# Grouped and GELU experts: the sorting inverted by one-hot products, rows gathered block by block instead of scattered and read back

**Profile.** How to read it: one execution, slowest core, us unless ns; L and a number is a source line. 1 busy time by engine, 2 the same in 40 slices (tenths; PEclk the granted TensorE clock), 3 DMA queues, 4 the chain that set the end, 5 groups by cost and what they waited for, 6 DMA issues and landing times. The chain is left out here.

```text
span 2419.1 us, 31517 instructions
## 1 busy us (share of the span) xinstructions
PE 2001.4 (83%) x10068; PEld 1437.2 (59%) x10088; DVE 1442.8 (60%) x2432; ACT 1033.5 (43%) x2293; POOL 1181.2 (49%) x947
## 2 busy tenths in 40 slices
PE   7794639957999999999987879789996899917996
PEld 5583327735555655655643648655674677707995
DVE  6587114454999999999998565621244266541222
ACT  3213113316788888888884353311221133301220
POOL 1300655542899899899896551050143155242221
PEclk9895769968999999999999889789897999858997
DMA  7003123350111111111110000310122000151112
GB/s 292 12 1 88 66 75 109 96 153 36 36 53 47 43 53 41 49 53 36 54 54 18 28 13 1 93 53 1 52 68 83 12 1 1 30 173 49 39 38 85
DMA packets 76348, 138.34 MB, mean 57 GB/s; under 512 B 13761, under 2 KB 63136, under 8 KB 71261
## 3 DMA queue, kind: packets, MB, share of 16 engines
q1 hardware_dynamic: 62110, 110.81, 15.4%
q0 software_dynamic: 14080, 25.53, 3.1%
HBM read 93.04 MB, written 46.30 MB: 58 GB/s over the span
## 5 line engine op out<-in xcount | busy, mean ns | idle before, releaser
L2031 POOL TENSOR_TENSOR mamba_seen<-mamba_state,mamba_c_all 128x774 f32<-128x774 f32 x256 | 440.5, 1738 | 85.7 <-DVE mamba_state L2328 82.1
L2328 DVE TENSOR_TENSOR_SCAN mamba_state<-mamba_decay,mamba_inject_ps 128x774 f32<-128x774 f32 x256 | 450.0, 1758 | 1.9 <-ACT mamba_decay L2237 1.9
L2111 PE MATMUL mamba_y_ps<-mamba_seen,bimamba_ident 128*128 128x387 f32 x1024 | 376.3, 489 | 1.6 <-POOL mamba_seen L2031 1.5
L2237 ACT ACTIVATE mamba_decay<-mamba_dt,mamba_A 128x256 f32<-128x256 f32 x768 | 329.6, 499 | 10.6 <-DVE mamba_state L2328 9.0
L2314 DVE TENSOR_TENSOR mamba_inject_ps<-mamba_dtu,mamba_b_ps 128x774 f32<-128x774 f32 x256 | 248.0, 969 | 23.1 <-PE mamba_b_ps L2097 13.9
L2111 PEld LDWEIGHTS mamba_y_ps<-mamba_seen,bimamba_ident 128*128 128x128 f32 x1024 | 176.7, 192 | 86.6 <-POOL mamba_seen L2031 3.9
L3192 POOL TENSOR_TENSOR collab_keys<-collab_k_all,collab_mixing 108x1548 f32<-108x1548 f32 (+1 forms) x32 | 89.8, 2826 | 111.8 <-PE collab_s_ps L3479 58.5
L1571 POOL DMA_INDIRECT geluexp_z<-geluexp_mlp_sent_rows,geluexp_mlp_rows x40 | 53.0, 1325 | 151.1 <-DVE geluexp_mlp_sent_rows L1668 142.9
L2097 PE MATMUL mamba_b_ps<-mamba_parts,bimamba_sel 128*128 128x258 bf16 x256 | 71.9, 281 | 62.1 <-DVE mamba_inject_ps L2314 58.6
L1596 PE MATMUL geluexp_mlp_hid_ps<-geluexp_mlp_xt,geluexp_mlp_held 96*128 96x128 f32 x960 | 115.7, 278 | 0.0
L1342 POOL DMA_INDIRECT grouped_z<-grouped_mlp_sent_rows,grouped_mlp_rows x80 | 77.8, 972 | 77.3 <-DVE grouped_mlp_sent_rows L1468 58.4
(11 more groups left out here) (776 smaller groups left out, 4621.5 us busy)
## 6 DMA issues: line engine op xcount, KB each, us to landing
mamba_c_all<-mamba_c SPq DMA_DIRECT2D x32, 1032.0 KB, 5.5
grouped_xs<-embed_empty SPq DMA_DIRECT2D x1, 7760.0 KB
grouped_mlp_rows<-grouped_xs SPq DMA_DIRECT2D x20, 388.0 KB
grouped_x_tok<-grouped_z SPq DMA_DIRECT2D x16, 384.0 KB, 6.4
geluexp_up<-in_geluexp_up SPq DMA_DIRECT2D x1, 4608.0 KB, 26.2
geluexp_down<-in_geluexp_down SPq DMA_DIRECT2D x1, 4608.0 KB, 36.9
shared_xs<-embed_empty SPq DMA_DIRECT2D x1, 3880.0 KB
geluexp_xs<-embed_empty SPq DMA_DIRECT2D x1, 3880.0 KB
```

The source lines that it names most:

```text
L2031: pool.tensor_tensor(seen[:, s % SEEN_BUFS].rearrange("p (c n) -> p c n", c=IC), state[:, s % STATE_BUFS].rearrange("p (c n) -> p c n", c=IC),
L2111: mm = pe.matmul(y_ps[:, i, 0:PART], ident[:], seen[:, s % SEEN_BUFS, i * PART:(i + 1) * PART], start=False, stop=(n == STATES - 1))
L2237: ins = act.activation(decay[:, buf, c, :, a:b], by_item(dt[:, t % 2])[:, c, :, a:b], ACT.Exp, scale=A[:, back(t), c, n:n + 1])
L2328: dve.tensor_tensor_scan(flat[0], flat[1], flat[2], 0.0, ALU.mult, ALU.add).then_inc(sem["scanned"], 1)
```

**Starting point.**

| quantity | value |
|---|---|
| time, median of 3 runs | 2419.18 us (2417.32 to 2423.06) |
| the profiled execution's own time, and its span | 2420.87 us, 2419.1 us |
| busy share PE, DVE, POOL, ACT | 83%, 60%, 49%, 43% |
| mean granted clock of TensorE | 0.897 of full speed |
| DMA, mean over the span | 57 GB/s, 138.34 MB in all |
| filling the three sorted buffers with empty rows | 7760, 3880 and 3880 KB, at the very start |
| expert blocks | 80 grouped, 40 shared, 40 GELU |

**Reference program.**

```python
# layer 0, cut
scores = jax.nn.softmax(xt @ gate_w + gate_b, axis=-1)
...                                        # best 4 of 8 groups, then best 4 experts
w = jnp.take_along_axis(orig_scores, idx, axis=1) * SCALE
w_full = jnp.zeros((T, E), xt.dtype).at[jnp.arange(T)[:, None], idx].add(w)
up = jax.nn.silu(jnp.einsum('td,edh->teh', xt, Wu) + bu)
gt = jnp.einsum('td,edh->teh', xt, Wg) + bg
y = jnp.einsum('teh,ehd->td', up * gt * w_full[:, :, None], Wd) + w_full @ bd
sh = jax.nn.silu(xt @ sWu + sbu) * (xt @ sWg + sbg)
y = y + sh @ sWd + sbd

# layer 3, cut
weights, sel = jax.lax.top_k(jax.nn.softmax(x @ router_w.T), 2)
ys = gelu(x[token] @ w1[expert]) @ w2[expert]      # for each chosen pair
out = zeros.at[token].add(ys * weights)
```

**Patch.** In the grouped and the GELU stage the sorted buffer goes. The normalised tokens are stored once in their own order (`stored`), by 9 plain transfers during `route`. Each pair's place is split into a block number and a spot in the block. For each chunk and choice, POOL and DVE build a one-hot row of 128 spots, and DVE builds rows over the blocks that hold, at the pair's block, its number (counted from 1) and its weight. PE multiplies the two and sums over all chunks and choices in one bank, so that each spot of each block shows which pair lies there, and its weight; places that stay zero are empty. DVE turns this into a source row, a target row and a weight for each spot. POOL then gathers each block's 128 rows from `stored` with one indirect transfer: the first 40 (grouped) or 16 (GELU) at once, the others one by one beside the sends. In the grouped stage this stands ahead of and beside the shared MLP, in the GELU stage in the block of the experts. ACT no longer copies each token k times. At the start of the kernel only the buffer of the shared experts is filled. The same steps in `expert_blocks` and `ungated_blocks` are shown once.

```diff
-                for name, experts, k in ROUTED:
+                for name, experts, k in SCATTERED:
...
-                sp.wait_ge(sem["emptied"], 16 * len(ROUTED))
+                sp.wait_ge(sem["emptied"], 16 * len(SCATTERED))
...
+                if inverse:
+                    for j, (c0, cn) in enumerate(TPAIRS):
+                        n = chunk_rows(c0)
+                        sp.wait_ge(normed, j + 1)
+                        sp.dma_start(inverse["stored"][c0 * BLK:c0 * BLK + cn * n, :].rearrange("(c p) f -> p c f", p=n),
+                                     x_tok[0:n, c0:c0 + cn, 0, 0:D]).then_inc(inverse["x_stored"], 16)
...
-                pool.iota(x_tok[:, :, :, D:D + 1].bitcast(mybir.dt.int32), pattern=[[BLK, TC], [T, k], [0, 1]], base=0,
-                          channel_multiplier=1).then_inc(consts, 1)
+                if inverse:
+                    pool.iota(inverse["ids"][:], pattern=[[T, k], [BLK, TC]], base=1, channel_multiplier=1,
+                              allow_small_or_imprecise_dtypes=True).then_inc(consts, 1)
+                else:
+                    pool.iota(x_tok[:, :, :, D:D + 1].bitcast(mybir.dt.int32), pattern=[[BLK, TC], [T, k], [0, 1]], base=0,
+                              channel_multiplier=1).then_inc(consts, 1)
...
+                if inverse:
+                    pool.iota(inverse["blocks"][:], pattern=[[1, NB]], base=0, channel_multiplier=0,
+                              allow_small_or_imprecise_dtypes=True).then_inc(inverse["counted"], 1)
+                    pool.iota(inverse["spots"][:], pattern=[[1, BLK]], base=0, channel_multiplier=0,
+                              allow_small_or_imprecise_dtypes=True).then_inc(inverse["counted"], 1)
...
-                    for i in range(1, k):
+                    for i in range(1, 1 if inverse else k):
                         act.activation(x_tok[0:n, c0:c0 + cn, i, 0:D], x_tok[0:n, c0:c0 + cn, 0, 0:D], ACT.Copy)
...
-                link(dve.tensor_copy(x_tok[:, :, :, D + 1].rearrange("p c j -> p j c"), pick[:, 0:k]))
+                if not inverse:
+                    link(dve.tensor_copy(x_tok[:, :, :, D + 1].rearrange("p c j -> p j c"), pick[:, 0:k]))
...
-                link(dve.tensor_copy(pos[:], pos_f[:]))
+                if inverse:
+                    link(dve.tensor_scalar(inverse["block"][:], pos_f[:], 1 / BLK, 1 / 256 - 0.5, ALU.mult, ALU.add))
+                    link(dve.tensor_scalar(inverse["block"][:], inverse["block"][:], ROUND, ROUND, ALU.add, ALU.subtract))
+                    link(dve.scalar_tensor_tensor(out=inverse["spot"][:], in0=inverse["block"][:], scalar=-float(BLK),
+                                                  in1=pos_f[:], op0=ALU.mult, op1=ALU.add))
+                else:
+                    link(dve.tensor_copy(pos[:], pos_f[:]))
...
+
+
+HOT = 3
+ON_POOL = {2: 1, 4: 3}
+
+
+def inverse_tiles(nc, st, dram, name, E, k, ring, x_tok):
+
+    NB = slots_of(E, k)
+    return dict(k=k, NB=NB, G=ring, stored=dram[name + "_stored"],
+                ids=st.sb("ids", [BLK, k, TC]), block=st.sb("block", [BLK, k, TC]), spot=st.sb("spot", [BLK, k, TC]),
+                spots=st.sb("spots", [BLK, BLK]), blocks=st.sb("block_row", [BLK, NB]),
+                hot=st.sb("hot", [BLK, HOT, k, BLK]), values=st.sb("values", [BLK, HOT, k, 2, NB]),
+                gone=st.sb("gone", [BLK, NB]), row=st.sb("row", [BLK, NB]), over=st.sb("over", [BLK, k - 1, NB]),
+                source=st.sb("source", [BLK, NB], mybir.dt.uint32), target=st.sb("target", [BLK, NB], mybir.dt.uint32),
+                weight=st.sb("weight", [BLK, NB]), rows=[x_tok[:, i % 16, 1 + i // 16, 0:D] for i in range(ring)],
+                x_stored=st.sem("x_stored"), counted=st.sem("counted"), spots_pool=st.sem("spots_pool"), spots_dve=st.sem("spots_dve"),
+                summed=st.sem("summed"), index_step=st.sem("index_step"), index_ready=st.sem("index_ready"),
+                rows_loaded=[st.dma_sem(f"rows_loaded{i}") for i in range(ring // 2)])
+
+
+def spots_on_pool(pool, v, c):
+    n = chunk_rows(c)
+    if c == 0:
+        pool.wait_ge(v["counted"], 2)
+    if c >= HOT:
+        pool.wait_ge(v["summed"], c - HOT + 1)
+    for j in range(ON_POOL[v["k"]]):
+        ins = pool.tensor_scalar(v["hot"][0:n, c % HOT, j, :], v["spots"][0:n], v["spot"][0:n, j, c:c + 1], None,
+                                 ALU.is_equal)
+    ins.then_inc(v["spots_pool"], 1)
+
+
+def spots_on_dve(dve, v, c, pick):
+    n = chunk_rows(c)
+    k = v["k"]
+    if c == 0:
+        dve.wait_ge(v["counted"], 2)
+    if c >= HOT:
+        dve.wait_ge(v["summed"], c - HOT + 1)
+    for j in range(k):
+        block = v["block"][0:n, j, c:c + 1]
+        for i, value in enumerate((v["ids"][0:n, j, c:c + 1], pick[0:n, j, c:c + 1])):
+            dve.tensor_scalar(v["values"][0:n, c % HOT, j, i, :], v["blocks"][0:n], block, value, ALU.is_equal, ALU.mult)
+    for j in range(ON_POOL[k], k):
+        ins = dve.tensor_scalar(v["hot"][0:n, c % HOT, j, :], v["spots"][0:n], v["spot"][0:n, j, c:c + 1], None,
+                                ALU.is_equal)
+    ins.then_inc(v["spots_dve"], 1)
+
+
+def sum_spots(pe, v, c, found_ps):
+    n = chunk_rows(c)
+    k = v["k"]
+    pe.wait_ge(v["spots_pool"], c + 1)
+    pe.wait_ge(v["spots_dve"], c + 1)
+    for j in range(k):
+        mm = pe.matmul(found_ps, v["hot"][0:n, c % HOT, j, :],
+                       v["values"][0:n, c % HOT, j].rearrange("p i b -> p (i b)"),
+                       start=(c == 0 and j == 0), stop=(c == TC - 1 and j == k - 1))
+    mm.then_inc(v["summed"], 1)
+
+
+def read_index(dve, v, found_ps):
+    k, NB = v["k"], v["NB"]
+    found = found_ps[:, 0:NB]
+    dve.wait_ge(v["summed"], TC)
+    dve.tensor_copy(v["weight"][:], found_ps[:, NB:2 * NB]).then_inc(v["index_step"], 1)
+    dve.tensor_scalar(v["gone"][:], found, 0.0, NOWHERE, ALU.is_equal, ALU.mult).then_inc(v["index_step"], 1)
+    dve.tensor_scalar(v["row"][:], found, -1.0, 0.0, ALU.add, ALU.max).then_inc(v["index_step"], 1)
+    for m in range(1, k):
+        dve.tensor_scalar(v["over"][:, m - 1], found, m * T + 0.5, float(T), ALU.is_ge, ALU.mult).then_inc(v["index_step"], 1)
+    dve.wait_ge(v["index_step"], k + 2)
+    dve.tensor_tensor(v["gone"][:], v["row"][:], v["gone"][:], ALU.add).then_inc(v["index_step"], 1)
+    for m in range(1, k):
+        dve.wait_ge(v["index_step"], k + 2 + m)
+        dve.tensor_tensor(v["row"][:], v["row"][:], v["over"][:, m - 1], ALU.subtract).then_inc(v["index_step"], 1)
+    dve.wait_ge(v["index_step"], 2 * k + 2)
+    dve.tensor_copy(v["source"][:], v["row"][:]).then_inc(v["index_ready"], 1)
+    dve.tensor_copy(v["target"][:], v["gone"][:]).then_inc(v["index_ready"], 1)
+
+
+def fetch_rows(pool, v, b, last_token):
+    i = (b // 2) % (v["G"] // 2)
+    pool.indirect_dma_start(out=v["rows"][b % v["G"]], out_offset=None, in_=v["stored"],
+                            in_offset=bass.IndirectOffsetOnAxis(ap=v["source"][:, b:b + 1], axis=0),
+                            bounds_check=last_token, oob_is_err=False).then_inc(v["rows_loaded"][i], 16)
+
+
+def rows_fetched(engine, v, b):
+    pairs = v["G"] // 2
+    engine.wait_ge(v["rows_loaded"][(b // 2) % pairs], 32 * (b // 2 // pairs + 1))
+
+
+def fetch_first(pool, name, v):
+    last_token = held_bound(pool, f"last_token_{name}", T - 1)
+    pool.wait_ge(v["x_stored"], 16 * len(TPAIRS))
+    pool.wait_ge(v["index_ready"], 1)
+    for b in range(v["G"]):
+        fetch_rows(pool, v, b, last_token)
+    return last_token
...
-                scatter(pool)
+                if v:
+                    for c in range(TC):
+                        spots_on_pool(pool, v, c)
+                    fetch_first(pool, name, v)
+                else:
+                    scatter(pool)
...
                 pe.wait_ge(loaded, count)
+                if v:
+                    for c in range(TC):
+                        sum_spots(pe, v, c, found_ps)
                 if w_full is not None:
...
+                if v:
+                    for c in range(TC):
+                        spots_on_dve(dve, v, c, pick)
+                    read_index(dve, v, found_ps)
...
+        def rows_here(engine, b):
+            if v:
+                rows_fetched(engine, v, b)
+            else:
+                engine.wait_ge(rows_loaded[b // FETCH % 3], 16 * (b // FETCH // 3 + 1))
+
+        def x_row(b, m):
+            half = slice(m * HALF, (m + 1) * HALF)
+            return v["rows"][b % v["G"]][:, half] if v else rows[:, b // FETCH % 3, b % FETCH, half]
+
+        def target_row(b):
+            return v["target"][:, b:b + 1] if v else rows[:, b // FETCH % 3, b % FETCH, D:D + 1].bitcast(mybir.dt.uint32)
+
+        def weight_row(b):
+            return v["weight"][:, b:b + 1] if v else rows[:, b // FETCH % 3, b % FETCH, D + 1:D + 2]
+
...
+                if not v:
+                    sp.wait_ge(scattered, 16 * TC * k)
```

(103 more changed lines are left out.)

**Effect.** Run time went up by 0.64%.

The changed kernel took 2437.29 us (median of 5; 2431.49 to 2437.82), the kernel before in the same rounds 2419.89 us (2417.32 to 2423.06). The ratio is 1.0064, 95% interval 1.0049 to 1.008: 0.6% slower, and above the whole range of the prediction.

A forecast was written before the change was run, and what follows sets the result against it. In both stages the way from routing's end to the first expert block, then the blocks' pace, was taken to decide. Terms -24 (GELU), -2 and +22 (grouped), -6 (overlap) made -10: 2409 us, range 2394 to 2426.

The forecast's parts named there:

- the price of the one-hot work: Ahead of the first blocks: DVE needs 1.9 us a chunk, 32 us (grouped), and 1.0 us a chunk, 17 us (GELU).
- POOL's double issue: Grouped stage, first 40 blocks: gather plus send take 2.56 us against 1.8 a block, 30 us, 22 lost after deduction.
- a ring of buffers: Grouped blocks: a ring of four lets PE run ahead, taking about 8 us off the 30 us loss.
- The GELU stage saves by starting its blocks early: GELU stage: first block after 24 us instead of 47.9 us, 24 us saved.
- 2 us for the index: GELU stage, ahead of the first block: reading the index takes 2 us.
- PE, which the prediction had out of the way: GELU stage's one-hot work: PE's 34 short products stay below DVE's 17 us.
- The later GELU gathers hide behind blocks of 4.8 us: GELU blocks: two POOL issues take 2.6 us against 4.8 us a block, so later gathers hide.
- The time to the first grouped block stays about the same: Grouped stage, one-hot work to first block: 89 us against 90.8 before, 2 us saved.
- The 40 gathers: Grouped stage, after one-hot work and index: 40 gathers take POOL 51 us, all issued before the stage ends.
- A deduction of 6 us: Whole sum: short DVE operations probably overlap better than priced, -6 us.
- The smaller emptying at the start brings nothing: Kernel start: emptying two buffers fewer leaves nothing, since that stage computes longer than it empties.
- The rival that was named: One-hot phases half as long again, +24 us, double issue full 30; half of both about 2431 us; slower given 0.19.

**Why the kernel became slower, and why the prediction missed.**

The prediction was 2409 us (2394 to 2426); the kernel took 2437.3, against 2419.9 before. The main cause of the loss is that POOL issues two indirect transfers for each of the first 40 grouped blocks, a gather for a later block and a send. They take 2.65 us of its time, and the block itself takes 1.74 us. With the gathers of blocks 40 to 79 replaced by plain loads of the same bytes from SP, and nothing else changed, the 80 blocks took 137.4 us instead of 171.1 and the kernel 2401.8 us instead of 2437.3 (2422.0 for the kernel before in the same rounds).

The prediction had this mechanism, and gave it 22 us; against the kernel before it cost 29. The step that failed most is the price of the one-hot work: 32 and 17 us in the two stages, of which 6 were then taken off again for overlap, 43 in all. It measured 40.9 and 20.0, 61 in all, so 18 of the 27 us between the forecast change of -10 and the measured one of +17 come from it. Another 7 are the price of POOL's double issue, from which 8 us had been taken off for a ring of buffers, and 3 are routing, which the prediction left out.

Point by point:

- **The GELU stage saves by starting its blocks early: right, too large.** The prediction was 24 us saved (first block 24 us after the start of the work, down from 47.9); the trace shows 28.0, so 19.9 saved, and the GELU stage's change alone made the kernel 19.3 us faster (2402.7 against 2422.0 us). Two terms were small: 17 us for the one-hot work measured 20, and 2 us for the index measured 3. In the one-hot work DVE alone needed 18.6 us without a pause, 1.10 us a chunk instead of 1.0, and PE, which the prediction had out of the way, ran at a granted clock of 0.50, needed 1.09 us a chunk and was done 1.3 us after DVE. Which of the two would hold the phase up if the other were faster, no run separates.
- **The later GELU gathers hide behind blocks of 4.8 us: right.** From the first block to the first store of the result the kernel took 220.6 us against 221.1.
- **The grouped stage's blocks are slowed by POOL's double issue: the mechanism was right, its size was not.** The gross loss was put at 40 x 0.75 = 30 us and then cut to 22, because the ring of four buffers between DVE's scaling and POOL's send would let PE run ahead. The blocks took 29.1 us longer than before, and 33.7 longer than with plain loads. PE did run ahead: while the gathers lasted, a send started 8.1 us after its block was scaled, against 0.7 with the plain loads. But such a lead is only lent. From the first send to the 40th the changed kernel took 103.5 us against 67.5 with the plain loads, 36.0 lost; then POOL caught up with what lay in the ring, and the other 40 sends took 65.8 us against 68.4. The ring gave back 2.6 us and not 8. The price of a block was also off: 1.80 us was the mean with the row loads of the old kernel in it, and without them it is 1.74 us, against 2.65 for the two issues, so 0.91 us a block and not 0.75.
- **The time to the first grouped block stays about the same (89 us against 90.8): wrong, it is 96.8.** The term that failed is the one-hot work, 32 us predicted and 40.9 measured: DVE took 2.31 us a chunk on average instead of 1.9, and PE's last products another 1.6 us. An operation of 80 columns on DVE follows the last after 0.23 us, not 0.20, and 38 of DVE's 152 steps were longer, most of them about 0.36. With all one-hot rows moved from POOL to DVE the long steps were gone (0.23 throughout), so they are the price of POOL's working beside it, about 5 us of the 40.9. The 40 gathers took 52 us, 51 predicted; with those too replaced by plain loads the first block came 13.7 us sooner.
- **A deduction of 6 us, since short DVE operations would overlap better than priced: wrong in sign.** Both one-hot phases were longer than priced, by 9 and 3 us.
- **Routing is untouched: it was left out of the sum, and the GELU stage's grew by 3.4 us.** 1.3 us of it is on ACT, by the traces of before and after: the table load for the exponential, which ran during an earlier wait (2125.37 us, 3 us ahead of its use) while ACT still copied the tokens, now starts when the input is there (2162.23, then the exponential at 2163.53). About 1.8 us is SP, which issues its last store at 2178.3 us, after DVE has finished at 2176.3, and so ends the stage later. Moving the stores to ACT took away that end but cost far more, since one issue stood for 19.1 us on ACT.
- **The smaller emptying at the start brings nothing: right.** The stretch up to the first linear-attention work differs by run with the granted clock (76.6 to 81.0 us with the same work), not with the bytes.
- **The rival that was named, DVE and POOL in each other's way in the one-hot phases (+24) plus the full price of the double issue (30), 2431 us with half of both: this came close, in part for another reason.** The double issue cost 29.1 us, nearly the full price. The one-hot phases went 12 us over theirs, half of the 24, but only about 5 of the 12 are DVE held up by POOL; the rest is DVE's own pace and PE's last products behind it.

Summed as the prediction was: -20 in the GELU stage, +6 ahead of the first grouped block, +29 in its blocks between the traces of before and after, +3 of routing, make +18; the measured difference is 17.4. The pieces that the change leaves alone differ by up to 5 us between the two traces, in both directions, and nearly cancel.

The deeper account of the grouped stage is a count. Before, POOL issued 68 scatters and 80 sends; after, 80 gathers (one for each padded block, not for each chunk and choice) and 80 sends, at 1.3 us each. The indirect issues went from 148 to 160, 40 of them now fall on blocks that leave POOL no room for a second issue, and 41 us of new work came ahead of them. In the GELU stage the count grew as well (34 to 40), but only two gathers stand ahead of the first block, and the blocks are long enough to hide the rest.

**What to carry to other kernels.**

Price a software-issued indirect transfer as time of its engine, and count all of them in the stage: a gather moved beside the blocks is free only if the block is longer than all issues that fall on it (here 4.8 us against 2.6 in one stage, 1.74 against 2.6 in the other). Do not credit a ring of buffers with the lead that it allows: the lead is lent while the slow engine falls behind, and what stays is only what that engine makes up afterwards (here 2.6 us). When short operations are added by the hundred, take their pace from start to start, beside what the other engines will be doing, and take nothing off it for overlap. When the pace of a loop is read from a trace, take it from the loop without the part that the change removes.

**What the runs showed of the hardware.**

- A DVE tensor_scalar of 80 columns and two per-partition scalars lasts 0.30 us but its successor starts after 0.23; one of 128 columns with one scalar after 0.20. While POOL worked on its own 51 tensor_scalars (0.62 us each for 128 columns, where 0.4 had been expected), 38 of DVE's steps became longer, most of them about 0.36; without them none did.
- One plain DMA issue can stand for 19 to 20 us when megabytes of weights are under way, on SP and on ACT alike, and then everything behind it on that engine stands too.
- An indirect gather of 128 rows of 768 bytes costs POOL about as much as a scatter: medians of 1.01 us for both directions in the changed kernel, at a pitch of 1.31 to 1.33, where the scatters took 0.97 and 1.28 before.
- With the copies gone from ACT a table load of 1.28 us came onto the path. Behind a copy it had started 3.1 us ahead of its use; with no copy in front it started only when the function's input had come. That the copies are the reason is read from the two traces and shown by no run of its own.
